# Two-layer attention and expert network on one core: four projections of the next batch issued earlier in the step

**Profiler page.** One profiled execution on the slowest core, in us unless ns is written; L12 is line 12 of the kernel. 1 busy time (PEld: TensorE's weight loads), 2 busy tenths in 40 slices (PEclk: granted clock), 3 DMA queues, 4 the chain that ended last, 5 costly groups with the idle time before them and its releaser, 6 DMA issues.

```text
span 1199.2 us, 26006 instructions
## 1 busy us (share of the span) xinstructions
PE 1003.0 (84%) x8388; PEld 690.6 (58%) x8388; DVE 1019.4 (85%) x3185; ACT 753.9 (63%) x1690; POOL 758.2 (63%) x1096
## 2 busy tenths in 40 slices
PE   4566889899898989899898989989798989988873
PEld 2334556565665656565665656566565656665642
DVE  3889888999989898998989899998989899996333
ACT  1554658575766757576665858576675757675541
POOL 3735645675866767676775767586775767675551
PEclk9688999999999999999999999999999999999997
DMA  6400000000000000100000010000000010000000
GB/s 204 144 27 29 17 17 17 30 14 24 27 20 29 20 18 14 37 14 21 30 21 17 17 33 14 24 26 21 29 21 17 14 36 14 7 27 8 13 8 7
DMA packets 25839, 33.83 MB, mean 28 GB/s; under 512 B 3394, under 2 KB 23146, under 8 KB 25706
## 3 DMA queue, kind: packets, MB, share of 16 engines
q1 hardware_dynamic: 25706, 32.18, 8.7%
HBM read 22.97 MB, written 1.64 MB: 21 GB/s over the span
## 4 chain that ended last, share of the span: by engine, by line
PE 54%; DVE 22%; issue 11%; POOL 6%; ACT 5%; DMA 1%; SPq 0%; POOLq 0%; DVEq 0%; another core or an unknown queue 0%; ACTq 0%
PE PA L428 13%; PE PB L428 11%; PE TB L465 8%; DVE R L1120 8%; DVE V L1099 8%; PE S L428 7%; PE C L428 5%; PE S0a L428 4%; PE S0b L428 4%; ACT XE L838 2%; POOL WT L1191 2%; DVE nb L1029 2%; DVE stats L935 1%; POOL rstd L1168 1%; POOL XN L1172 1%
## 5 line engine op out<-in xcount | busy, mean ns | idle before, releaser
L1120 DVE MATCH_REPLACE8 R<-V,R 128x361 f32<-128x361 f32 (+1 forms) x624 | 318.5, 516 | 0.0
L1099 DVE MAX8 V<-R 128x8 f32<-128x361 f32 (+1 forms) x624 | 300.2, 518 | 2.5
L1191 POOL TENSOR_TENSOR WT<-E,ER 128x361 f32<-128x361 f32 (+1 forms) x208 | 197.9, 956 | 123.6 <-ACT ER L769 123.5
L747 ACT ACTIVATE PT<-TB 128x384 f32<-128x384 f32 (+1 forms) x416 | 198.6, 477 | 94.2 <-PE TB L465 92.8
L428 PE MATMUL S<-K,QB 128*128 128x361 f32 (+1 forms) x424 | 165.7, 479 | 16.9 <-POOL K L1235 13.9
L1029 DVE TENSOR_REDUCE nb<-S 128x1 f32<-128x361 f32 (+1 forms) x196 | 101.3, 517 | 81.4 <-PE S L428 81.3
L465 PE MATMUL TB<-ident_sb,WT 128*128 128x128 f32 (+1 forms) x624 | 105.6, 279 | 35.8 <-POOL WT L1191 35.2
L465 PE MATMUL TB<-ident_sb,E 128*128 128x128 f32 (+1 forms) x624 | 105.1, 278 | 29.1 <-ACT E L909 21.4
L1205 POOL TENSOR_SCALAR nb<-V 128x1 f32<-128x1 f32 (+1 forms) x208 | 37.8, 191 | 140.8 <-DVE V L1099 131.8
L769 ACT ACTIVATE ER<-R,nb 128x361 f32<-128x361 f32 (+1 forms) x208 | 122.9, 595 | 1.5 <-DVE R L1120 1.5
L909 ACT ACTIVATE E<-S,nb 128x361 f32<-128x361 f32 (+1 forms) x196 | 110.4, 563 | 20.6 <-DVE nb L1029 19.1
(11 more groups left out here) (165 smaller groups left out, 2165.0 us busy)
## 6 DMA issues: line engine op xcount, KB each, us to landing
ctxT<-in_ctxT SPq DMA_DIRECT2D x32, 361.0 KB, 3.1
KS<-KP SPq DMA_DIRECT2D x32, 180.5 KB, 2.2
PT<-in_w_up SPq DMA_DIRECT2D x4, 704.0 KB, 5.8
PT<-in_w_down SPq DMA_DIRECT2D x8, 256.0 KB, 3.7
Xin<-in_x SPq DMA_DIRECT2D x16, 100.0 KB
QR<-QR SPq DMA_DIRECT2D x32, 50.0 KB, 1.9
out<-X SPq DMA_DIRECT2D x16, 100.0 KB
PT<-in_w_down SPq DMA_DIRECT2D x8, 96.0 KB, 3.9
```

The costliest lines, as they stand in the source:

```text
L747: last = nc.scalar.activation(dst, src, func if bias is None else ACT.Identity, **({} if bias is None else {"bias": bias}))
L1099: ins = nc.vector.max(out=V8[0:n, q, r, :], in_=src)
L1120: ins = nc.vector.match_replace(out=r_of(t)[0:n, :], in_to_replace=V8[0:n, q, r, :], in_values=src, imm_value=GONE)
L1191: nc.gpsimd.tensor_tensor(WT[q][0:n, 0:KEYS], E[q][0:n, :], ER[q][0:n, :], ALU.subtract).then_inc(w0_ready, 1)
```

**Old kernel.**

| | before |
|---|---|
| time, median of 3 | 1203.57 us (1202.0 to 1205.47) |
| the profiled execution, its time | 1201.27 us |
| the profiled execution, its span | 1199.2 us |
| TensorE (PE) matmul busy | 1003.0 us (84%) |
| VectorE (DVE) busy | 1019.4 us (85%) |
| ScalarE (ACT) busy | 753.9 us (63%) |
| GpSimd (POOL) busy | 758.2 us (63%) |
| mean granted TensorE clock, share of full | 0.97 |
| chain that ended last | PE 54%, DVE 22%, issue 11%, POOL 6%, ACT 5% |

**Reference program.**

```python
# layer 0: attention over the top 32 keys
Q = _split_heads(x @ Wq.T + bq, N_HEADS)
K = _split_heads(knowledge_embeddings @ Wk.T + bk, N_HEADS)
V = _split_heads(knowledge_embeddings @ Wv.T + bv, N_HEADS)
scores = jnp.einsum('bhsd,bhnd->bhsn', Q, K) / SCALE
topk_scores, topk_indices = jax.lax.top_k(scores, k)
sparse_weights = jax.nn.softmax(topk_scores, axis=-1)
...
# the whole: two layers, each attention and then a feed-forward part
x = x + _L0_xattn_ref(_layernorm(x, axis=-1), ctx_1024, ...)
x = x + _L0_ffn_ref(_layernorm(x, axis=-1), ...)      # 8 experts, top 2, and a shared one
x = x + _L1_xattn_ref(_layernorm(x, axis=-1), ctx_1024, ctx_1024, ...)   # rotary, full softmax
x = x + _L1_ffn_ref(_layernorm(x, axis=-1), ...)      # operands on a 6-bit grid
```

**Change tried.** Four projections of the `prep` batch are issued at other ticks by TensorE, and read out at the same ticks by ScalarE: keys `k0a` from 19 to 8, keys `k0b` from 22 to 13, value chunk `v0_2` from 21 to 8, value chunk `v0_0` from 22 to 5. The bank orders follow. The load of the next `ctxT` waits for `k0b`, the last reader of the old one, instead of for the last projection of the step. The waits for the first loads move to tick 5.

```diff
-        plan_a += [("v1_0", 1), ("cx1T", 3), ("cx0T", 1), ("v1_1", 1), ("k1b", 1), ("xn1T", 1), ("sh_up", 1), ("v0_1", -1), ("q0", -1),
-                   ("xeT0", 1)]
-        plan_a += [(f"up{x}", 1) for x in range(len(UPS))] + [("k0a", -1), ("k0b", -1), ("xn2T", 1), ("q1", 1)]
-        plan_b += [("k1a", 1), ("out1", 3), ("out0", 1), ("gate", 1), ("xn0T", -1), ("v1_2", 1), ("xeT1", 1), ("moe", 1),
-                   ("v0_2", -1), ("v0_0", -1), ("xqT", 3), ("ff", 3)]
+        plan_a += [("v1_0", 1), ("cx1T", 3), ("cx0T", 1), ("v1_1", 1), ("k1b", 1), ("k0a", -1), ("xn1T", 1), ("sh_up", 1), ("v0_1", -1), ("q0", -1),
+                   ("k0b", -1), ("xeT0", 1)]
+        plan_a += [(f"up{x}", 1) for x in range(len(UPS))] + [("xn2T", 1), ("q1", 1)]
+        plan_b += [("k1a", 1), ("out1", 3), ("v0_0", -1), ("out0", 1), ("v0_2", -1), ("gate", 1), ("xn0T", -1), ("v1_2", 1), ("xeT1", 1),
+                   ("moe", 1), ("xqT", 3), ("ff", 3)]
...
# SyncE, ahead of the load of ctxT
-                        before = Step(st.off - 1)
-                        if before.batch(1):
-                            A.wait_full(sp, before, "q1")
-                        else:
-                            B.wait_full(sp, before, "v0_0")
+                        A.wait_full(sp, Step(st.off - 1), "k0b")
...
# TensorE
+                if prep and k == 5:
+                    if st.off == FIRST_STEP:
+                        pe.wait_ge(early_loaded, 16 * len(EARLY))
+                    pe.wait_ge(ctx_loaded, prep.n(16, 16))
+                    values(B, PB, st, "v0_0", "wv0", 0, ctxT).then_inc(B.full, 1)
...
                 if prep:
+                    if k == 8:
+                        keys(A, PA, st, "k0a", "wk0", 0, ctxT).then_inc(A.full, 1)
+                        values(B, PB, st, "v0_2", "wv0", 2, ctxT).then_inc(B.full, 1)
+                    if k == 13:
+                        keys(A, PA, st, "k0b", "wk0", 1, ctxT).then_inc(A.full, 1)
                     if k == 10:
-                        if st.off == FIRST_STEP:
-                            pe.wait_ge(early_loaded, 16 * len(EARLY))
-                        pe.wait_ge(ctx_loaded, prep.n(16, 16))
                         values(A, PA, st, "v0_1", "wv0", 1, ctxT).then_inc(A.full, 1)
...
-                if prep:
-                    if k == 19:
-                        keys(A, PA, st, "k0a", "wk0", 0, ctxT).then_inc(A.full, 1)
-                    if k == 22:
-                        keys(A, PA, st, "k0b", "wk0", 1, ctxT).then_inc(A.full, 1)
-                    if k == 21:
-                        values(B, PB, st, "v0_2", "wv0", 2, ctxT).then_inc(B.full, 1)
-                    if k == 22:
-                        values(B, PB, st, "v0_0", "wv0", 0, ctxT).then_inc(B.full, 1)
...
# ScalarE: the read of each bank moves to the same tick as its projection
+                if prep and k == 5:
+                    read_values(B, PB, st, "v0_0", V0[prep.par], 0)
...
+                    if k == 8:
+                        read(A, st, "k0a", [(K0[prep.par][:, 0, :], PA[:, 0:KEYS], bk0[:, 0:1])])
+                        read_values(B, PB, st, "v0_2", V0[prep.par], 2)
+                    if k == 13:
+                        read(A, st, "k0b", [(K0[prep.par][:, 1, :], PA[:, 0:KEYS], bk0[:, 1:2])])
```

More of the change, by code:

```diff
@@ L587, in work @@
                         turn_back(mid, C0, CT0, ct0_ready, c0_turned)
+                if prep and k == 5:
[3 more added lines that the diff above has]
+                    values(B, PB, st, "v0_0", "wv0", 0, ctxT).then_inc(B.full, 1)
+                if mid:
                     if k == 5:
@@ L845, in work @@
                         square(st, len(UPS) - 1)
[L846 to L854, removed]
                 if mid:
```

**Estimate beforehand.** The prediction took TensorE to bound a step's second half, with VectorE becoming the limit first once 4.7 us of TensorE work leave. It took 1.2 us a step over some 15 steps, 18 us off 1203.6: 1186 us, range 1169 to 1203.

**Outcome.** Run time went down by 0.51%.

| | before | changed |
|---|---|---|
| time, median of 12 runs each | 1204.25 us (1201.83 to 1210.08) | 1199.06 us (1194.89 to 1207.3) |
| ratio of the times | | 0.9949, 95% interval 0.9927 to 0.9972 |
| the profiled execution, its time | 1201.27 us | 1199.89 us |
| the profiled execution, its span | 1199.2 us | 1198.1 us |
| mean granted TensorE clock | 0.970 | 0.962 |

The change is worth half a per cent, 5 us. The forecast was 1186 us, with 1169 to 1203 as range: the direction and the range held, but the gain is less than a third of the 18 us that were forecast. The changed kernel's runs lie further apart than those of before here, 12.4 us against 8.3; but 13 more runs of the kernel before, taken beside the experiments, lie 13.2 us apart, so no difference in spread is shown.

What follows compares the result with a forecast made beforehand.

Steps and rivals of the forecast that it cites:

- The cost of k0b: Tick 13: k0b stands ahead of v1_2, so the 1.22 us hole is pushed, not filled; costs about 1.2 us.
- the gain of a step: Whole step: taken as 1.2 us shorter, over some 15 steps 18 us off 1203.6.
- 3.3 us for TensorE: By the step's end: what TensorE could gain, with 4.7 us of its work leaving the second half.
- capped by VectorE at 1.9 us: VectorE can give back at most its 3.1 us of idle time less k0b's 1.2 us delay, about 1.9 us.
- The floor of the second stretch: Second half: VectorE becomes the limit first; GpSimd's layer norm between experts and q1 holds part of the gain too.
- 3.1 us of VectorE's idle time: From tick 19 on: VectorE waits for scores, idle for 1.37 and 1.70 us, the most it can give back.
- VectorE's first half as never idle: First half of a step: VectorE busy for 7.70 of 7.70 us, TensorE for only 5.50.
- The moves to ticks 5 and 8: v0_0 fits the 1.22 us CX wait, costing nothing; k0a and v0_2 (2.4 us) meet 2.2 us idle, nearly free.
- The feared slower case: Ticks 8 and 13: readouts and bank orders delay scores about 2 us; step grows 0.5 us, 1211 us; chance of slower 0.12.

**Why the prediction was right in direction and three times too large.**

**The granted clock was left out; this is the larger part of the miss.** The forecast summed durations at the full clock and priced TensorE's new idle time at nothing. That is the first step that failed. In the changed kernel TensorE waits 1.63 us before transposing the second layer norm's output, and is busy for only 3.50 of the 5.55 us before that. Behind it the granted clock fell from 2.4 to 1.2 GHz (0.50 from 611.20 to 614.40 us, for one) in 6 of 13 full steps of the profiled execution, and each such step took 1.3 to 2.8 us more. With 1.2 us of useless matmuls put into the wait the kernel took 1188.0 us instead of 1199.06, and these 13 steps took 881.34 instead of 890.89 us. So about 10 us of gain were lost to a slower clock. The kernel before had no such wait: three of the four projections that were moved away (v0_2, k0b and v0_0) were what filled the time until the layer norm was ready. It had one fall in these steps all the same (a step of 69.87 us), and with k0b alone moved two steps had falls (74.29 and 70.17 us). All of these begin at the end of two waits, of 1.27 or 1.36 us and then of 0.93 us, which the changed kernel filled. The Trainium skill says on its page "TensorE: Matmul & The Clock Gate", under "A second HAM failure mode: psum-queue depth-cycling", of one bf16 kernel that its TensorE idled briefly between groups of matmuls often enough for its clock to swing between the two levels. The trace here agrees in part: the clock swings in the middle of a busy pipeline too, but behind a single wait of 1.63 us per step, and no fall is left in these steps once that wait is filled.

**The cost of k0b was sized right, the gain of a step was not.** The forecast had k0b at tick 13 push the wait for the experts' inputs (XE) by about 1.2 us instead of filling it, and that is what happened: the first stretch of a step, from the add behind the first attention to the add behind the experts, grew from 37.75 to 38.46 us, and with k0b put back at tick 22 it is 37.22 us. The second step that failed is the sum behind it, 3.3 us for TensorE capped by VectorE at 1.9 us, taken as 1.2 us a step over some 15 steps. Measured was 0.54 us in an undisturbed one of 13 full steps (68.31 to 67.77). VectorE's idle time in it went from 5.2 to 4.8 us: 0.7 us more in the first stretch and 1.1 us less in the second, from the add behind the experts to the next add behind the first attention. The second stretch could return only 1.25 us (30.56 to 29.31), and it returned the same 1.2 us when k0b alone was gone from it (29.35) and when only the value chunks v0_2 and v0_0 were (29.31). So the 1.2 us that k0b cost bought nothing. With k0b back at tick 22 and the other three projections early, a step takes 66.5 us, the wait before xn2T is 0.55 us, no clock falls from 137 to 1027 us, and the kernel takes 1171.4 us. Without the clock falls the forecast would have looked better than it was: the changed kernel with the useless matmuls is 11.7 us shorter than before in the profiled executions, and of these only 7.0 us are 13 steps at 0.54 us. Another 3.2 us come from the start, which the forecast didn't treat apart, and 2.0 us from steps of the kernel before that were longer than its 68.31 us, less 0.5 us at the end.

**The floor of the second stretch was named rightly, as VectorE first, and sized wrongly.** The 3.1 us of VectorE's idle time in the second half that the forecast wanted to draw on doesn't go to zero: in the changed kernel 1.6 us of idle time stay in the second stretch, 0.53 us of it inside VectorE's own chain over the last tile (0.17 before) and 0.55 us ahead of the last residual add (as before). The forecast also read VectorE's first half as never idle, from 7.70 us of it; the whole first stretch of the kernel before has 2.5 us of idle time, 1.82 us of them in one wait for scores. What the layer norm holds back is 0.4 us: with its aggregate issued 1.2 us earlier the second stretch fell from 29.31 to 28.95 us, and VectorE's two waits for TensorE in it, 0.25 and 0.55 us, were gone.

**The moves to ticks 5 and 8 were free, as forecast.** The waits of 1.22, 1.26 and 0.93 us there became 0.36, 0 and 0 us, and VectorE didn't wait in that part: 7.76 us busy of 7.76. The feared slower case, ScalarE's extra readouts delaying scores in ticks 5 to 9, did not come about.

**The main cause of the measured outcome.** The early v0_0, k0a and v0_2 are worth 31.5 us (1171.38 us with k0b left at tick 22, against 1202.9 us in the runs of before beside it). k0b at tick 13 takes some 26 us of that away again, in two ways. Directly it costs 16.6 us (1188.0 us with k0b early and the hole filled, against 1171.38 us), 1.24 us in each of the 13 full steps. Through the hole that it leaves ahead of the layer norm, behind which TensorE's clock falls, it costs about 10 us more (a gain of 14.9 us over the kernel before with the hole filled, and of 5.2 us without). About 5 us of gain are left.

**What to carry to other kernels.**

Work that sits ahead of a wait on another engine is cheap where it is, even if its engine looks full: before moving it, find the next wait that its engine can't get past and ask whether the move shortens anything behind it. Put work into a hole only if what ends the hole doesn't depend on the engine's own queue; k0b stood ahead of v1_2, whose readout came before the XE that ends the hole, and so it moved the hole. And price new idle time on TensorE: here 1.6 us of it a step cost about 10 us in clock, and 13 steps had gained 7.

**What the runs showed of the hardware.**

- TensorE's granted clock fell to 1.2 GHz behind one wait of 1.63 us, with the engine busy for 3.50 of the 5.55 us before (0.50 from 611.20 to 614.40 us). It didn't fall each time: with the same 3.50 us busy of 5.52 us a step earlier it stayed at 2.4 GHz, and of 13 steps six show a fall. With the wait down to 0.55 us or 0.41 us no fall is seen over some 890 us; with 0.25 us there is one, and it stands behind another wait of TensorE, 2.87 us for GpSimd's K.
- That wait isn't the only one that a fall can stand behind. The kernel before has one at 165.4 us and the kernel with k0b alone moved has them from 169.8 to 183.6 us and at 381.4 us, each at the end of two waits, of 1.27 or 1.36 us and then of 0.93 us. Waits of 1.26 or 1.27 and 0.93 us stand in the other steps of these kernels too, without a fall.
- A fall behind the layer norm costs 1.3 to 1.6 us of step time as a rule: the eight matmuls of q1 took 2.00 instead of 1.11 us, the 24 small ones behind them 1.16 instead of 0.71 us. In the longest of these steps it was 2.8 us, and there the clock was 0.50 from 747.80 to 754.40 us, about twice as long.
- Useless matmuls can pay: 1.2 us of them a step took 0.9% off the time of the changed kernel (1188.0 against 1199.06 us).
